# Attention kernel: rotary sums all on VectorE in each group's first unit, maximum products ahead of the scores

**Profile.** How to read it: one execution, slowest core, us unless ns; L and a number is a source line. 1 busy time by engine, 2 the same in 40 slices (tenths; PEclk the granted TensorE clock), 3 DMA queues, 4 the chain that set the end, 5 groups by cost and what they waited for, 6 DMA issues and landing times.

```text
span 1140.9 us, 21240 instructions
## 1 busy us (share of the span) xinstructions
PE 1058.2 (93%) x6960; PEld 667.2 (58%) x6960; DVE 814.3 (71%) x1982; ACT 559.5 (49%) x821; POOL 786.1 (69%) x445
## 2 busy tenths in 40 slices
PE   3989997798999899989999999989998999899997
PEld 3889995445656455655564556555655565555453
DVE  7999988668666766676667666776677767767533
ACT  4645544554454445444544454445444544445544
POOL 3456635677777667776777677767776777678764
PEclk9999999799999899999999999999999999899999
DMA  5553226242124212421242124212422241212100
GB/s 197 171 163 104 101 91 187 66 112 57 38 57 130 75 39 56 130 74 38 56 130 74 38 56 129 57 55 56 111 65 66 56 111 56 74 38 56 39 2 19
DMA packets 61830, 92.05 MB, mean 81 GB/s; under 512 B 23234, under 2 KB 41028, under 8 KB 61260
## 3 DMA queue, kind: packets, MB, share of 16 engines
q1 hardware_dynamic: 61772, 91.37, 28.3%
HBM read 47.57 MB, written 16.78 MB: 56 GB/s over the span
## 4 chain that ended last, share of the span: by engine, by line
PE 65%; DVE 7%; issue 4%; ACT 3%; POOL 2%; DMA 1%; SPq 1%; DVEq 0%; ACTq 0%; POOLq 0%
PE a_bank_s L1375 17%; PE a_bank_o L1398 17%; PE a_bank_f L1298 9%; PE a_bank_f L110 7%; PE a_bank_d L1411 5%; PE a_bank_m L1344 5%; PE a_bank_s L1385 5%; DVE a_scanned L1158 3%; PE a_bank_f L1286 2%; DVE kept_work L1128 2%; ACT kept_qs L1080 1%; DVE kept_work L1122 1%; PE a_bank_d L1353 1%; DVE a_qsin L1123 1%; DMA kept_xT<-scratch_xt 1%
## 5 line engine op out<-in xcount | busy, mean ns | idle before, releaser
L1158 DVE CUSTOM_DVE_ANT_0 a_scanned<-a_bank_m,a_alibi 128x512 bf16<-128x512 f32 x502 | 326.2, 687 | 237.2 <-PE a_bank_m L1344 234.9
L1080 ACT ACTIVATE kept_qs<-a_bank_s 128x1024 f32<-128x1024 f32 x256 | 262.2, 1024 | 325.6 <-PE a_bank_s L1385 302.8
L970 POOL TENSOR_TENSOR a_psum<-a_psum,kept_qs 128x1024 f32<-128x1024 f32 x126 | 301.2, 2390 | 16.2 <-ACT kept_qs L1080 9.4
L966 POOL TENSOR_TENSOR a_psum<-kept_qs 128x1024 f32<-128x1024 f32 x64 | 153.2, 2393 | 212.2 <-ACT kept_qs L1080 107.4
L1375 PE MATMUL a_bank_s<-a_q,a_k 64*128 64x512 f32 x1536 | 244.3, 423 | 22.6 <-ACT kept_qs L1080 21.5
L1398 PE MATMUL a_bank_o<-kept_qs,a_v 128*64 128x512 f32 x1024 | 255.8, 615 | 1.5 <-ACT kept_outs L1034 1.3
L1375 PEld LDWEIGHTS a_bank_s<-a_q,a_k 64*128 64x128 f32 x1536 | 128.8, 186 | 146.4 <-issue 66.5
L1398 PEld LDWEIGHTS a_bank_o<-kept_qs,a_v 128*64 128x64 f32 x1024 | 63.9, 138 | 123.7 <-issue 110.5
L1344 PE MATMUL a_bank_m<-a_k,a_q 64*128 64x512 f32 x502 | 103.1, 405 | 6.3 <-DVE a_mx L1158 5.7
L1385 PE MATMUL a_bank_s<-a_qrow,a_krow 64*128 64x512 f32 x512 | 102.3, 395 | 0.0
L955 POOL TENSOR_TENSOR a_ol<-kept_outs,a_oh 128x512 fp32r<-128x512 f32 x64 | 82.8, 1294 | 14.8 <-ACT a_oh L1051 14.6
(11 more groups left out here) (201 smaller groups left out, 1762.3 us busy)
## 6 DMA issues: line engine op xcount, KB each, us to landing
a_alibi<-in_alibi SPq DMA_DIRECT2D x32, 512.0 KB, 3.9
kept_work<-a_qsin SPq DMA_DIRECT2D x124, 128.0 KB, 2.3
kept_xT<-scratch_xt SPq DMA_DIRECT2D x16, 512.0 KB, 5.7
kept_xT<-scratch_xt SPq DMA_DIRECT2D x32, 256.0 KB, 6.3
kept_qs<-in_x SPq DMA_DIRECT2D x8, 512.0 KB, 4.1
scratch_xt<-kept_outs SPq DMA_DIRECT2D x8, 512.0 KB, 4.6
scratch_xt<-xTl SPq DMA_DIRECT2D x8, 512.0 KB, 5.3
scratch_res<-kept_acc SPq DMA_DIRECT2D x8, 512.0 KB, 3.2
```

The lines of the kernel that those rows point to most:

```text
L966: pool.tensor_tensor(psum[:], p[:, 0], p[:, 1], ALU.add).then_inc(psum_done, 1)
L970: pool.tensor_tensor(psum[:], psum[:], p[:, kt], ALU.add).then_inc(psum_done, 1)
L1080: act.activation(p[:, kt], bank_s[:], ACT.Exp).then_inc(exp_done, 1)
L1158: dve.tensor_tensor_reduce(out=scanned[:, j], in0=bank[:, j], in1=alibi[:, g % 2, i // TT, j], scale=1.0, scalar=LOWEST, op0=ALU.add, op1= ...
```

**Timings so far.**

- time, median of 3 runs: 1146.71 us (1145.35 to 1148.35)
- profiled execution, its own time: 1142.72 us
- span of the profile: 1140.9 us
- TensorE busy: 1058.2 us (93%)
- VectorE busy: 814.3 us (71%)
- GpSimd busy: 786.1 us (69%)
- ScalarE busy: 559.5 us (49%)
- granted TensorE clock, mean: 0.979

**Task.**

```python
x = L0_attn_x                                   # 8 x 512 x 256
xn = _layernorm(x, axis=-1)
q = (xn @ Wq)  # 16 heads of 64
k, v = (xn @ Wk), (xn @ Wv)  # 4 heads of 64, each used by 4 query heads
q = q * cos + _rotate_half(q) * sin
k = k * cos + _rotate_half(k) * sin
attn = jnp.einsum('bhqd,bhkd->bhqk', q, k) / math.sqrt(HD)
attn = attn + slopes[None, :, None, None] * rel[None, None, :, :]
out = jnp.einsum('bhqk,bhkd->bhqd', jax.nn.softmax(attn, axis=-1), v)
x = x + out.reshape(b, l, H * HD) @ Wo + _L0_ffn_ref(xn, ...)
```

**Change tried.** The sums of GpSimd go to VectorE. In the loop, VectorE makes both sums of queries, and the second of the keys, in unit 0 of a group, after that unit's maxima; ScalarE rounds the queries in units 1 and 2 of every group. TensorE makes `maxima` before `scores` in each unit. In the third group VectorE's two products for the next queries both stand in unit 5. Before the loop, the products of group 1 and their sums stand around the first group's maxima instead of between them, TensorE makes the queries of group 1 in one piece, ScalarE issues the DMAs of the low part of the first maxima, and GpSimd's clearing of `krow` waits for three copies of VectorE.

```diff
--- before.py
+++ after.py
@@ -856,7 +856,8 @@
 
         def place_max(f, g):
 
-            for row, src, ready in ((ROW_MAX, nmh, neg_hi), (ROW_MAX + 1, nml, neg_lo)):
+            rows = ((ROW_MAX, nmh, neg_hi), (ROW_MAX + 1, nml, neg_lo))
+            for row, src, ready in rows[:1] if isinstance(f, int) and f == 0 else rows:
                 sp.wait_ge(ready, f + 1)
                 for j in range(2):
                     at = j * HD + row
@@ -923,6 +924,7 @@
     @block.gpsimd
     def _(pool):
         pool.memset(mx[:], 0.0).then_inc(mem_set, 1)
+        pool.wait_ge(hi_set, 3)
         pool.memset(krow[:].bitcast(F32), 0.0).then_inc(mem_set, 1)
         for g in range(KV):
             pool.memset(qrow[:, g].bitcast(F32), 0.0).then_inc(mem_set, 1)
@@ -938,17 +940,6 @@
             pool.wait_ge(k_hi, 2 * b + n + 1)
             pool.tensor_tensor(k[:, 2 + n], kcos[:, n], k[:, n].bitcast(F32),
                                ALU.subtract).then_inc(k_lo, 1)
-
-        def sum_queries(f, n):
-            pool.wait_ge(swap_in, SWAP_IN * (f + 1))
-            pool.wait_ge(q_mul, 4 * (f + 1))
-            pool.wait_ge(q_sum, 2 * f + n)
-            pool.tensor_tensor(straight[:, n], straight[:, n], swapped[:, n], ALU.subtract).then_inc(q_sum, 1)
-
-        def sum_keys(b, n):
-            pool.wait_ge(kswap_in, SWAP_IN * (b + 1))
-            pool.wait_ge(k_sum, 2 * b + n)
-            pool.tensor_tensor(kcos[:, n], kcos[:, n], kswapped[:, n], ALU.subtract).then_inc(k_sum, 1)
 
         def output_lo(r, half, slot):
             pool.wait_ge(oh_done, r + 1)
@@ -978,11 +969,7 @@
             for g in range(KV):
                 s = 4 * b + g
                 for u in range(UNITS):
-                    if u == (3 if g >= 2 else 2) and rotates(b, g):
-                        sum_queries(s + 2, 1)
-                    if u == 2 and g == 3 and not is_last(b):
-                        sum_keys(b + 1, 1)
-                    if u == (3 if g >= 2 else 2) and rotates(b, g):
+                    if u == 2 and rotates(b, g):
                         lo_queries(s + 2, (g + 2) % KV, 0)
                     if u == 4 and rotates(b, g):
                         lo_queries(s + 2, (g + 2) % KV, 1)
@@ -1050,6 +1037,14 @@
                 act.wait_ge(wo_mm, 2 * TT * b)
             act.activation(oh[:, slot], o[:, half], ACT.Copy).then_inc(oh_done, 1)
 
+        def place_low_max(f, g):
+            act.wait_ge(rows_set, 4)
+            act.wait_ge(neg_lo, f + 1)
+            for j in range(2):
+                at = j * HD + ROW_MAX + 1
+                act.dma_start(qrow[at:at + 1, g].rearrange("o m (t c) -> o (m t) c", c=P).bitcast(F32),
+                              nml[j * 2 * TT:(j + 1) * 2 * TT, :].bitcast(F32)).then_inc(max_in, 16)
+
         act.wait_ge(kept.keyrows_in, 2 * 16)
         act.wait_ge(kept.slopes_in, 2 * 16)
         act.wait_ge(mem_set, 3)
@@ -1058,6 +1053,7 @@
             act.activation(*slope_rows(j, 0), ACT.Copy).then_inc(rows_set, 1)
         for half in range(2):
             values(0, half, (bank_o, bank_d)[half])
+        place_low_max(0, 0)
         for n in range(2):
             queries_hi(1, 1, n)
         act.wait_ge(w_in, 16)
@@ -1084,13 +1080,13 @@
                         keys_hi(b + 1, 0)
                     if u == 0 and g == 0 and past(b, 1):
                         keys_hi(b, 1)
-                    if u == (2 if g >= 2 else 1) and rotates(b, g):
+                    if u == 1 and rotates(b, g):
                         queries_hi(s + 2, (g + 2) % KV, 0)
                     if u == 2 and (past(b, 1) or g > 0):
                         invert(2 * s - 1)
                     if u == (3 if g == 2 else 2) and (past(b, 1) or g > 0):
                         output_hi(2 * s - 2, 0, (2 * g - 2) % OT, *before)
-                    if u == 3 and rotates(b, g):
+                    if u == 2 and rotates(b, g):
                         queries_hi(s + 2, (g + 2) % KV, 1)
                     if u == 4 and (past(b, 1) or g > 0):
                         output_hi(2 * s - 1, 1, (2 * g - 1) % OT, *before)
@@ -1194,15 +1190,13 @@
             dve.tensor_tensor(acc[:, t], bank[:, 0:D], acc[:, t], ALU.add).then_inc(acc_done, 1)
 
         dve.wait_ge(mem_set, 1)
+        for n in range(2):
+            turn_queries(1, n)
         for i in range(UNITS):
-            if i == 2:
-                for n in range(2):
-                    turn_queries(1, n)
-            if i == UNITS - 1:
-                for n in range(2):
-                    sum_queries(1, n)
             maxima(0, 0, i, FIRST[i % 2])
         negate(0)
+        for n in range(2):
+            sum_queries(1, n)
         for i in range(UNITS - AHEAD):
             maxima(0, 1, i, FIRST[i % 2])
         for n in range(2):
@@ -1226,22 +1220,24 @@
                         add_part(g, 1)
                     if (m := max_unit(b, g, u)):
                         maxima(*m)
+                    if u == 0 and g == 3 and not is_last(b):
+                        sum_keys(b + 1, 1)
+                    if u == 0 and rotates(b, g):
+                        for n in range(2):
+                            sum_queries(s + 2, n)
                     if u in (0, 1) and g == 2 and not is_last(b):
                         turn_keys(b + 1, u)
                     if u in (0, 1) and g % 2 == 1:
                         add_part(g, u + 2)
                     if u == 6 and g % 2 == 0:
                         add_part(g, 0)
-                    n = u - (0, 0, 2, 1)[g]
-                    if n == 0 and rotates(b, g):
-                        sum_queries(s + 2, 0)
                     if u == 3 and (past(b, 1) or g > 0):
                         normalize(2 * s - 1, 1)
                     if u == 4 and g == 2 and not is_last(b):
                         sum_keys(b + 1, 0)
-                    n = u - (5 if g == 2 else 4)
-                    if n in (0, 1) and projects(b, g):
-                        turn_queries(s + 3, n)
+                    for n in range(2):
+                        if u == (5 if g == 2 else 4 + n) and projects(b, g):
+                            turn_queries(s + 3, n)
                     if u == 7:
                         normalize(2 * s, 0)
 
@@ -1411,15 +1407,11 @@
                 last = pe.matmul(bank_d[j * HD:(j + 1) * HD], ones[:], psum[:, j], start=True, stop=True)
             last.then_inc(den_mm, 1)
 
-        queries(1, 0)
+        queries(1)
         for i in range(UNITS):
             maxima(0, 0, i, FIRST[i % 2], 1)
-            if i == 1:
-                queries(1, 1)
-            if i == 2:
-                values(0, bank_o)
-            if i == 3:
-                values(1, bank_d)
+            if i in (1, 2):
+                values(i - 1, (bank_o, bank_d)[i - 1])
         after_values(0, 1)
         transpose_maxima(0, 0)
         for i in range(UNITS - AHEAD):
@@ -1482,9 +1474,9 @@
                 s = 4 * b + g
                 nxt = not is_last(b)
                 for u in range(UNITS):
-                    scores(b, g, u)
                     if (m := max_unit(b, g, u)):
                         maxima(*m)
+                    scores(b, g, u)
                     if g % 2 == 1 and u < 2:
                         output_part(g, u + 2)
                     if u in (2, 3) and projects(b, g):
```

**Outcome.** The kernel now needs 2.5% less time.

The changed kernel takes 1119.65 us (median of 4 runs, 1116.98 to 1120.74) against 1147.53 us for the kernel before in the same comparison: ratio 0.9754, 95% interval 0.9725 to 0.9782. The profiled execution took 1120.74 us with a span of 1118.9 us. From here on the span falls by 22.0 us, less than the median by 27.9 us, because the profiled execution of the kernel before was one of its faster ones (1142.72 us).

A forecast was written before the change was run, and what follows sets the result against it. The prediction took TensorE to set the attention phase's pace, so only its waits or slowdowns could be won back. From 1147 us: -31 stalls, -5 transposes, +9 late query products, +6 undrained maxima, 0 start gave 1126 us, range 1113 to 1144.

The forecast's parts named there:

- The stalls: TensorE's waits before the third group's scores, behind VectorE's late sum and ScalarE; moving the sums to unit 0 removes up to 31 us.
- The 1.4 us: Score and following products after each stall: lower clock after idling, put at 1.4 us a stall over twelve or so matmuls.
- Maximum products ahead of the scores: In each unit: VectorE gets maxima about 1.4 us sooner, transposes wait for less of their 8.2 us; gain 5 us.
- New waits: Costs in the loop set against the gains: 9 us for later query products and 6 us for undrained maxima.
- keys turned late: Third group: 1.4 us more VectorE work before key products delays query products 1 to 1.5 us; 7 to 10 us in all.
- maxima not drained: TensorE asks for maxima ahead of the scores, before VectorE has drained earlier ones; some 6 us lost.
- The second danger: The loss of some 6 us from maxima VectorE has not drained when TensorE asks for them before the scores.
- The start: Before the loop: the change was held to alter order only and counted for 0.
- The other side: Sums still meet GpSimd, TensorE waits 1.2 us before scores in 31 groups: about 1153 us; slower by over 0.3% given 0.07.

**Why the prediction held, and where its terms did not.**

The forecast was 1126 us (1113 to 1144), faster with 0.86; measured were 1119.65 us against 1147.53 us. The main cause is the one that it named, and it is shown. In the third group of heads of every batch but the last the kernel before lets VectorE add two arrays in SBUF 0.11 us after GpSimd has begun to add up weights (0.36 us in the first batch). That sum then takes 2.84 us (2.59 us there) instead of 0.69 us, ScalarE waits for it before its next exponential, and TensorE waits 3 us for the exponential and then, in four of seven cases, runs at the lower clock. With that one sum moved two units ahead and nothing else changed, the kernel took 1121.43 us against 1145.45 us: most of the gain hangs on this one instruction. With nothing moved and GpSimd's addition cut from 1024 to 64 elements, the sum took 0.76 us, the stall 0.89 us and the kernel 1125.03 us against 1145.63 us. In the kernel before:

```profile
622.36 2.40 POOL L970 TENSOR_TENSOR a_psum<-a_psum,kept_qs 128x1024 f32<-128x1024 f32 x1 [0.85 <-ACT kept_qs L1080]
622.47 0.09 DVE L1158 DVE_READ_ACCUMULATOR2_ANT a_mx<- 128x1 f32 x1
622.47 2.84 DVE L1128 TENSOR_TENSOR kept_work<-kept_work 128x512 f32<-128x512 f32 x1
...
625.34 0.63 ACT L1015 ACTIVATE a_q<-kept_work 128x512 fp32r<-128x512 f32 x1 [3.15 <-DVE kept_work L1128]
625.88 0.58 ACT L1041 ACTIVATE kept_outs<-a_bank_d 128x512 f32<-128x512 f32 x1
626.49 0.63 ACT L1043 ACTIVATE kept_outs<-kept_outs 128x512 f32<-128x512 f32 x1
627.03 1.01 ACT L1080 ACTIVATE kept_qs<-a_bank_s 128x1024 f32<-128x1024 f32 x1
...
628.09 1.65 PE L1375 MATMUL a_bank_s<-a_q,a_k 64*128 64x512 f32 x6 [2.97 <-ACT kept_qs L1080]
```

GpSimd's addition ends at 624.76 us and the sum 0.55 us later. The same distance stands where the two meet otherwise: in a fourth group the sum starts 0.93 us behind an addition of 2.40 us, takes 2.03 us and ends 0.56 us behind it. TensorE doesn't wait for that one, so a meeting of the two need not cost time. VectorE's products of a PSUM bank with an array in SBUF stay at 0.69 us beside such additions. The Trainium skill says this in "SBUF — State Buffer", section "Who interferes with whom": a VectorE instruction with two inputs in SBUF contends with a GpSimd instruction that reads SBUF, and the later one is blocked until the earlier is done. The trace agrees with that (2.84 us against 0.69 us).

Point by point. A stretch is the time from the transposes of one group's maxima to those of the next group's; the kernel before and the changed one are compared by their two profiles.

- **The stalls, forecast at 7 x (3.0 + 1.4) = 31 us.** Right in cause and in the sum. Of the 3.0 us each the list of waits from 300 us on shows six; the seventh ends at 277.50 us after 2.74 us. The seven stretches to a third group, which hold them, are 31.0 us shorter. The 1.4 us, for matmuls at a lower clock behind a stall, are right only on average. Here are windows of the kernel before (start:end, length, busy time of PE, PEld, DVE, ACT, POOL, then the granted clock):

```profile
619.00:625.00 6.00, 6.00 (x48) 4.03 (x44) 5.29 (x9) 1.03 (x1) 4.79 (x2) 1.00 0.48 102
625.00:628.10 3.10, 0.13 (x4) 0.01 (x2) 2.44 (x7) 2.73 (x5) 2.49 (x2) 0.94 0.42 144
628.10:632.00 3.90, 3.90 (x16) 2.06 (x18) 2.52 (x7) 2.01 (x3) 3.81 (x3) 0.61 0.00 0
632.00:638.00 6.00, 5.71 (x33) 2.40 (x31) 4.68 (x9) 2.55 (x4) 2.73 (x3) 1.00 0.01 3
```

  TensorE idles for 3 us, and in the 3.9 us that follow it is granted 0.61, that is 1.2 GHz for most of them and 2.4 GHz for the rest. The stall of the next batch is as long, but the clock stays at 1.00 behind it and the six products take 0.96 us instead of 1.65 us:

```profile
745.15 0.96 PE L1375 MATMUL a_bank_s<-a_q,a_k 64*128 64x512 f32 x6 [2.97 <-ACT kept_qs L1080]
```

```profile
745.15:749.00 3.85, 3.85 (x22) 1.63 (x22) 3.54 (x7) 2.02 (x3) 3.74 (x3) 1.00 0.00 0
```

  In the three stretches where the clock stayed up the change gained 3.0 to 3.3 us, in the four where it fell 4.6 to 6.1 us. What decides between them is not shown. It may also be why the kernel before varies (1143.68 to 1150.30 us in 13 runs, at a mean granted clock of 0.981 to 0.970), and why its median fell by 27.9 us and the profiles by 22.0 us only; no trace of its longer runs is there to show it.

- **Maximum products ahead of the scores, forecast at 5 us through the transposes.** Mis-sized, and incomplete. The waits of the transposes fell from 8.2 to 0.8 us, and the stretches to the second and fourth groups by 13.6 us, nearly all of it absent where only the sums were moved (1.4 us there). What the forecast did not see is that this order alone also cures the stall: with it and nothing else the kernel took 1129.35 us against 1145.63 us, since VectorE reached its sum before GpSimd's addition. On top of the moved sums it brings nothing that can be measured (1116.58 us without it, 1115.73 us with it, both with the old start).

- **New waits, forecast at 9 us for keys turned late and 6 us for maxima not drained.** Neither came in the changed kernel. TensorE has no wait for VectorE's products in the loop (2.3 us before), and the waits for maxima are 1.2 us in all. The second danger was real: with the order alone changed TensorE waited 9.2 us in ten places for maxima, and the moved sums took that away. A cost of that size came from elsewhere, over the seam of the loop: the seven stretches from a fourth group to the next batch's first grew by 13.9 us in all. Five of those seven seams are the loop's returns, and they are the long ones; the last section shows what TensorE does there.

- **The start, forecast at 0.** Wrong. The new start alone made the kernel 0.4% slower (medians 1151.33 against 1145.45 us; ratio 1.0041, 1.0015 to 1.0066). In the changed kernel VectorE makes the sums of group 1 behind all the maxima of group 0, and TensorE waits for the queries rounded behind them; this wait of 3.42 us is not there in the kernel before:

```profile
205.20 0.79 PE L1340 MATMUL a_bank_m<-a_k,a_q 64*128 64x512 f32 x2 [3.42 <-ACT a_q L1002]
```

  With the old start put back into the changed kernel it took 1115.73 us against 1119.65 us, in two comparisons whose intervals overlap.

So the total came out near (a fall of 21 us forecast, 22.0 us between the two profiles, 27.9 us between the medians) in part because misses cancel, which is luck: forecast -31 - 5 + 9 + 6 = -21 us, found -31.0 - 13.6 + 13.9 at the seam + 9.6 at the start (up to the third transposes) - 0.9 at the end = -22.0 us. Of the 9.6 us, 4.4 us are there with the old start too.

- **The other side, 1153 us, if the sums still met GpSimd and TensorE waited for VectorE in every unit.** It did not happen. Some sums do follow an addition too closely still, in the first groups, but the longest of the 62 takes 1.39 us, and TensorE waited 1.2 us in all for maxima. Its price didn't fit its condition either: the 1153 us count the 31 us of the stalls as saved, which they would not be if the sums still met GpSimd.

With GpSimd's addition cut the stretch to the third group shrank by 3.5 of the 4.7 us of the changed kernel. The other 1.2 us go with the place of the sum: moving it alone, with ScalarE's rounding left where it was, gave all 4.7 us. It cost something one group later: the seven stretches to a fourth group grew by 8.5 us. About half of that is seen in the trace: VectorE's sum of keys runs beside an addition of GpSimd there, takes 1.82 us, and TensorE waits for the rounded keys (4.4 us in six places). With all sums moved that wait is gone.

Open: which part of the start costs most was not tried.

**What to carry to other kernels.**

When an instruction in a trace lasts several times its median, look at what another engine had begun just before it, not at the queue in front of it; one short instruction, moved two units ahead, was worth 2.2% of the time here. Put sums of two SBUF arrays where GpSimd rests, and look where the next such sum lands when you have moved one. Two parts of a change that shorten the same wait do not add up, so run each alone, and look at the seam of the loop by itself.

**What the hardware showed that was not expected.**

In the kernels with the maximum products first, instructions of the loop were fetched anew at each of its five returns, and TensorE waited there. The rows are of the DMA queues (packets, MB, share): the kernel before, then the changed one.

```profile
q8 instruction: 25, 0.41, 0.2%
```

```profile
q8 instruction: 70, 1.15, 0.5%
```

That is 45 packets more, nine for each of the loop's five returns. All three kernels with that order (the changed one, the same with the old start, and the order alone) have 70; with only the sums moved, only one sum moved or only the new start there are 25, and the "issue" waits are absent. The kernel with the cut addition has 34, nine more than 25, and exactly one of its seven stretches over the seam is long, 28.88 us beside 26.53 to 26.63 us. Its nine packets lie in time at that one return: this queue moved none from 421 to 774 us, nine from 774 to 880 us and none from 880 to 1000 us, four of the nine in the window from 774 to 790 us, where TensorE has its two "issue" waits. The kernel before has none from 421 to 1020 us, over all of its returns.

```profile
q8 instruction: 4, 0.07, 1.7%
```

```profile
780.95 0.96 PE L1378 MATMUL a_bank_s<-a_q,a_k 64*128 64x512 f32 x6 [1.31 <-issue]
...
783.76 1.07 PE L1401 MATMUL a_bank_o<-kept_qs,a_v 128*64 128x512 f32 x2 [0.39 <-issue]
```

So one such fetch costs about 2.3 us. In the changed kernel the loop's five returns take 28.68 to 29.76 us, and the two other passages to a first group, into the loop and out of it, 27.08 and 26.98 us; against 27.03 us each the five lose 10.6 us, 6.9 us of it in the ten "issue" waits. The stretches to the second and fourth groups are 12.1 us shorter than with the sums moved alone, so nearly all that the order gains there is lost here. Packets, waits and long returns go together in eight kernels, but no kernel was run that changes the fetches alone, and why the order brings them is open.

The Trainium skill, in "Runtime: NRT & Kernel Launch", section "Instruction fetch mechanics", states that a taken branch to a place outside the fetched pages has to wait for a DMA of instructions. The added packets and the "issue" waits of 0.3 to 1.3 us at the loop's return agree with that.
